# Relative tables in wider matmuls with their splits on ScalarE and VectorE, logits turned and taken from raw rows, the last router's splits moved, two projection jobs swapped

### What is the reference?

```python
x = x + L0_conv(gn(x))   # linear attention along columns (w_qkv0) and along rows (w_qkv1), summed
x = x + L1_conv(gn(x))   # softmax attention with tables of relative positions, below
t = t + L2_attn(ln(t))
t = t + L2_ffn(ln(t))    # one of 8 experts, by argmax of the logits
t = t + L3_attn(ln(t))
t = t + L3_ffn(ln(t))    # 4 of 8 experts and a shared one

# L1_conv, the tables: for each query (h, w), 16 numbers along each axis
rel_h = jnp.einsum('bhwc,hkc->bhwk', rq, Rh)
rel_w = jnp.einsum('bhwc,wkc->bhwk', rq, Rw)
attn = attn + rel_h[:, :, :, :, None] + rel_w[:, :, :, None, :]

# L2_ffn                                    # L3_ffn
logits = jnp.einsum('btd,ed->bte', x, Wg)   # gate = einsum(x, Wg) + routing_bias
selected = jnp.argmax(logits, axis=-1)      # top_k(gate, 4), softmax over the chosen
```

### Which lines change?

In `relative`, four units (axis, tile of features) over all tokens replace eight, with 128 columns of queries to a matmul. ScalarE evicts each bank once, as float32, and makes both bfloat16 casts from there; VectorE makes both subtractions; GpSimd has no work. The six loads of the first relative stack stand behind the spills. In `normalise` for a router the logits come out as 8 rows by 256 tokens and are transposed back; with `raw` (fourth sublayer) raw rows are transposed and multiplied, and the logits are corrected by mean and deviation at the end; with `halves` (sixth) ScalarE casts and VectorE subtracts the tokens' halves there, and not in `route`. The routing bias is loaded in the normalisation. The row job of the first sublayer comes before the column job.

```diff
 def relative(...)
-        UNITS = [(half, axis, t) for half in range(2) for axis in range(2) for t in range(KD)]
-        PER_BANK = 8
+        UNITS = [(axis, t) for axis in range(2) for t in range(KD)]
+        HALVES = 2 * len(UNITS)
...  sync
-                    if c == SLOTS:
-                        for s in spilled:
-                            sp.wait_ge(s, 16)
-                        for i in range(6):
-                            stacks.load_rel(sp, scr_r, 0, i)
-                for s in spilled:
-                    sp.wait_ge(s, 16 * len(UNITS) // SLOTS)
+                for i, s in enumerate(spilled):
+                    sp.wait_ge(s, 16 * (2 if i < SLOTS - 1 else 1))
+                for i in range(6):
+                    stacks.load_rel(sp, scr_r, 0, i)
+                sp.wait_ge(spilled[SLOTS - 1], 32)
...  tensor
-                    for g in range(2):
-                        if c >= SLOTS:
-                            pe.wait_ge(part1, 2 * (c - SLOTS) + g + 1)
-                        for i in range(PER_BANK):
+                    for g in range(4):
+                        if u >= 2:
+                            pe.wait_ge(ready, 4 * (u - 2) + g + 1)
+                        for i in range(4):
...  scalar
-                        act.activation(in_order(F[:, c % SLOTS, :], c, g), bank(c, g), ACT.Copy, scale=4.0).then_inc(ready, 1)
-                        act.activation(in_order(PT[:, c % SLOTS, 0, :], c, g), bank(c, g), ACT.Copy,
-                                       scale=4.0).then_inc(part1, 1)
+                def first_part(c):
+                    act.wait_ge(ready, 4 * (c // 2) + 4)
+                    if c >= SLOTS:
+                        act.wait_ge(spilled[c % SLOTS], 16 * (c // SLOTS))
+                    act.activation(PT[:, c % SLOTS, 0], rel_half(c), ACT.Copy).then_inc(part1, 1)
+                def second_part(c):
+                    act.wait_ge(rest1, c + 1)
+                    act.activation(PT[:, c % SLOTS, 1], R1[:, c % 2], ACT.Copy).then_inc(part2, 1)
+                for u, (axis, t) in enumerate(UNITS):
+                    for g in range(4):
+                        act.wait_ge(done, 4 * u + g + 1)
+                        if u >= 2:
+                            act.wait_ge(rest1, 2 * (u - 1))
+                        act.activation(in_order(u, axis, g), bank(u, g), ACT.Copy, scale=4.0).then_inc(ready, 1)
+                        if u and g % 2 == 1:
+                            second_part(2 * (u - 1) + g // 2)
+                    first_part(2 * u)
+                    first_part(2 * u + 1)
+                second_part(HALVES - 2)
+                second_part(HALVES - 1)
...  vector (last_part(c): PT[c, 2] = R1 - PT[c, 1], after part2)
-                    dve.tensor_copy(PT[:, c % SLOTS, 1], R1[:, c % 2]).then_inc(part2, 1)
+                for c in range(HALVES):
+                    dve.wait_ge(part1, c + 1)
+                    if c >= 2:
+                        last_part(c - 2)
+                        dve.wait_ge(part3, c - 1)
+                    dve.tensor_tensor(R1[:, c % 2], rel_half(c), PT[:, c % SLOTS, 0], ALU.subtract).then_inc(rest1, 1)
+                last_part(HALVES - 2)
+                last_part(HALVES - 1)
...
-            @block.gpsimd
-                    pool.tensor_tensor(R1[:, c % 2], F[:, c % SLOTS], PT[:, c % SLOTS, 0], ALU.subtract).then_inc(rest1, 1)

 def normalise(...)
+        src = X if gn or raw else U
...  tensor, logits(b)
-                    for t in (2 * b, 2 * b + 1):
-                        last = matmuls(pe, ps[:, 4, t * ROUTED:(t + 1) * ROUTED], lambda k: RT[:, k, t * P:(t + 1) * P],
-                                       lambda k: WG[:, k, :], KD)
+                    matmuls(pe, lt_bank(b), lambda k: WG[:, k, :], lambda k: RT[:, k, b * SEQ:(b + 1) * SEQ],
+                            KD).then_inc(logits_done, 1)
+                def turn_logits(b):
+                    pe.wait_ge(lt_ready, b + 1)
+                    for t in (2 * b, 2 * b + 1):
+                        last = pe.transpose(ps[:, 4, t * ROUTED:(t + 1) * ROUTED], LT[:, t * P:(t + 1) * P],
+                                            ident[0:ROUTED, 0:ROUTED])
...  scalar
+                        if halves is not None:
+                            act.activation(halves[:, 0, :, tokens], pair(b), ACT.Copy).then_inc(halved, 1)
+                        act.activation(RT[:, :, tokens], pair(b), ACT.Copy).then_inc(evacuated, 1)
+                        if wg is not None and b:
+                            copy_logits(b - 1)
+                        if b == IMAGES // 2:
+                            split_weights()
+                            if raw:
+                                root()
...  vector, behind the normalised rows
+                if halves is not None:
+                    for b in range(IMAGES):
+                        dve.tensor_tensor(halves[:, 1, :, tokens], RT[:, :, tokens], halves[:, 0, :, tokens],
+                                          ALU.subtract).then_inc(w_lo, 1)
+                for i, (raw_w, split) in enumerate(splits):
+                    dve.tensor_tensor(split[:, 1], raw_w[:], split[:, 0], ALU.subtract).then_inc(w_lo, 1)
+                if raw:
+                    link(dve.tensor_tensor(CM[:], MV[:, :, 0:1].to_broadcast(each), SW[:].unsqueeze(1).to_broadcast(each),
+                                           ALU.mult))
+                    dve.wait_ge(logits_turned, IMAGES)
+                    link(dve.tensor_tensor(CM[:], made, CM[:], ALU.subtract))
+                    dve.tensor_tensor(made, CM[:], RS[:].unsqueeze(2).to_broadcast(each), ALU.mult).then_inc(normed, 1)

 def route(...)
-                    sp.dma_start(BG[:], bias.partition_broadcast(P)).then_inc(loaded, 16)
-                    act.activation(G["x_split"][:, 0], RT[:], ACT.Copy).then_inc(x_hi, 1)
-                    pool.tensor_tensor(G["w_split"][:, 0, 1], G["w_raw"][:], G["w_split"][:, 0, 0], ALU.subtract).then_inc(w_lo, 1)
-                    pool.wait_ge(x_hi, 1)
-                    pool.tensor_tensor(XS[:, 1], RT[:], XS[:, 0], ALU.subtract).then_inc(x_lo, 1)

 the first sublayer
-            project(nc, G, "p0", [(W0, True, G["v0"], scr["q0"], scr["k0"]), (W1, False, G["U"], scr["q1"], scr["k1"])],
+            project(nc, G, "p0", [(W1, False, G["U"], scr["q1"], scr["k1"]), (W0, True, G["v0"], scr["q0"], scr["k0"])],
```

More of the change, by code:

```diff
@@ L106, in inverse_root, with normalise @@
     link(dve.tensor_tensor(r, r, t, ALU.mult))
-def normalise(nc, G, name, norm, loads=(), splits=(), rests=True, stats_there=False, wg=None, eps=1e-5):
+def normalise(nc, G, name, norm, loads=(), splits=(), stats_there=False, wg=None, raw=False, halves=None, eps=1e-5):
     X, U, RT, ident, ps = G["X"], G["U"], G["RT"], G["ident"], G["psum"]
@@ L131, in normalise @@
         w_loaded, w_hi, w_lo = ph.sem("w_loaded"), ph.sem("w_hi"), ph.sem("w_lo")
-        WG = ph.sbuf("wg", [P, KD, ROUTED]) if wg is not None else None
         if wg is not None:
-            wg_loaded, logits_done = ph.sem("wg_loaded"), ph.sem("logits_done")
-        src = X if gn else U
+            WG = ph.sbuf("wg", [P, KD, ROUTED])
+            LT = ph.sbuf("logits_t", [ROUTED, TOKENS])
+            wg_loaded, logits_done, lt_ready, logits_turned, halved = (
+                ph.sem(s) for s in ("wg_loaded", "logits_done", "lt_ready", "logits_turned", "halved"))
+            lt_bank = lambda b: ps[0:ROUTED, 5 + b % 2, 0:SEQ]
+        if raw:
+            ONES = ph.sbuf("ones", [P, P])
+            CM = ph.sbuf("centre", [P, TILES, ROUTED])
+            SW = ph.sbuf("wg_sum", [P, ROUTED])
+            ones_there, summed = ph.sem("ones_there"), ph.sem("summed")
+        src = X if gn or raw else U
         mean = (lambda t: ME[:, 0, t:t + 1]) if gn else (lambda t: MV[:, t, 0:1])
@@ L163, in logits @@
                     pe.wait_ge(evacuated, b + 1)
-                    for t in (2 * b, 2 * b + 1):
-                        last = matmuls(pe, ps[:, 4, t * ROUTED:(t + 1) * ROUTED], lambda k: RT[:, k, t * P:(t + 1) * P],
-                                       lambda k: WG[:, k, :], KD)
-                    last.then_inc(logits_done, 1)
-                if wg is not None:
-                    pe.wait_ge(wg_loaded, 16)
+                    if b >= 2:
+                        pe.wait_ge(lt_ready, b - 1)
+                    matmuls(pe, lt_bank(b), lambda k: WG[:, k, :], lambda k: RT[:, k, b * SEQ:(b + 1) * SEQ],
+                            KD).then_inc(logits_done, 1)
+                def turn_logits(b):
+                    pe.wait_ge(lt_ready, b + 1)
+                    for t in (2 * b, 2 * b + 1):
+                        last = pe.transpose(ps[:, 4, t * ROUTED:(t + 1) * ROUTED], LT[:, t * P:(t + 1) * P],
+                                            ident[0:ROUTED, 0:ROUTED])
+                    last.then_inc(logits_turned, 1)
                 for b in range(IMAGES):
-                    if wg is not None and b >= 2:
```

(97 more changed lines are left out.)

61 lines of the change are left out of this document (27 added, 34 removed).

### Where does the old version spend its time?

One profiled execution on the slowest core, in us unless ns is written; L12 is line 12 of the kernel. 1 busy time (PEld: TensorE's weight loads), 2 busy tenths in 40 slices (PEclk: granted clock), 3 DMA queues, 4 the chain that ended last, 5 costly groups with the idle time before them and its releaser, 6 DMA issues. The chain is left out here.

```text
span 1990.0 us, 39157 instructions
## 1 busy us (share of the span) xinstructions
PE 1583.8 (80%) x13340; PEld 1256.0 (63%) x13340; DVE 1238.6 (62%) x2421; ACT 799.4 (40%) x1613; POOL 790.9 (40%) x962
## 2 busy tenths in 40 slices
PE   4958867889998588854594799639987999999990
PEld 2536645857765255534353366438877999999990
DVE  4657756266646766744126888455664777777776
ACT  2311112634543143431122266422115777777770
POOL 1332113240002600130431510037885878787870
PEclk8979978589998688875797799759998999999995
DMA  2558915354304733239313632104116666666645
GB/s 92 175 181 213 197 27 158 127 137 117 107 1 135 173 79 74 45 105 301 95 49 95 183 100 78 41 2 146 65 65 223 230 221 221 228 217 233 211 150 211
DMA packets 286766, 274.03 MB, mean 138 GB/s; under 512 B 59034, under 2 KB 263677, under 8 KB 280959
## 3 DMA queue, kind: packets, MB, share of 16 engines
q1 hardware_dynamic: 214839, 222.00, 36.0%
q10 hardware_dynamic: 63072, 28.66, 5.8%
q0 software_dynamic: 8688, 21.16, 2.9%
HBM read 194.74 MB, written 79.35 MB: 138 GB/s over the span
## 5 line engine op out<-in xcount | busy, mean ns | idle before, releaser
L831 DVE TENSOR_REDUCE a_maxima<-psum 128x2 f32<-128x512 f32 x384 | 256.9, 686 | 129.2 <-PE psum L611 69.6
L89 PE MATMUL psum<-e_x_split,e_up_split 128*128 128x256 f32 x2340 | 311.9, 283 | 7.5 <-DVE e_x_split L1824 7.5
L796 ACT ACTIVATE a_probs<-psum 128x512 f32<-128x512 f32 x384 | 224.8, 598 | 230.4 <-PE psum L633 138.6
L89 PEld LDWEIGHTS psum<-e_x_split,e_up_split 128*128 128x128 f32 x2340 | 292.9, 189 | 7.9 <-DVE e_x_split L1824 7.9
L1868 POOL TENSOR_TENSOR e_up_split<-e_up_raw,e_up_split 128x512 fp32r<-128x512 f32 x195 | 252.8, 1297 | 90.0 <-ACT e_up_split L1790 88.2
L1760 PE MATMUL psum<-e_down_split,e_hidden_split 128*128 128x256 f32 x1170 | 173.5, 284 | 0.4 <-DVE e_hidden_split L1850 0.4
L1760 PEld LDWEIGHTS psum<-e_down_split,e_hidden_split 128*128 128x128 f32 x1170 | 152.4, 188 | 0.6 <-DVE e_hidden_split L1850 0.6
L1845 DVE TENSOR_TENSOR psum<-psum,e_silu 128x256 f32<-128x256 f32 x195 | 83.7, 429 | 106.8 <-ACT e_silu L1811 106.7
L1829 DVE TENSOR_TENSOR e_down_split<-e_down_raw,e_down_split 128x256 fp32r<-128x256 f32 x195 | 146.6, 752 | 0.0
L611 PE MATMUL psum<-s_k_stack,s_q_stack 96*128 96x256 bf16 x512 | 120.6, 291 | 29.3 <-DVEq L814 22.5
L1790 ACT ACTIVATE e_up_split<-e_up_raw 128x512 fp32r<-128x512 f32 x195 | 121.4, 624 | 20.7 <-DMA e_up_raw<-in_w_ffn 20.7
(11 more groups left out here) (245 smaller groups left out, 3243.5 us busy)
## 6 DMA issues: line engine op xcount, KB each, us to landing
e_up_raw<-in_w_ffn SPq DMA_DIRECT2D x39, 1280.0 KB, 7.4
e_down_raw<-in_w_ffn SPq DMA_DIRECT2D x39, 640.0 KB, 4.2
s_q_stack<-scr_q SPq DMA_DIRECT2D x192, 128.0 KB, 3.2
s_k_stack<-scr_k SPq DMA_DIRECT2D x140, 128.0 KB, 3.1
scr_q<-p_parts SPq DMA_DIRECT2D x40, 384.0 KB, 2.7
scr_k<-p_parts SPq DMA_DIRECT2D x40, 384.0 KB, 3.1
scr_x<-empty_row ACTq DMA_DIRECT2D x1, 10140.0 KB, 47.1
e_x_pack<-scr_x SPq DMA_DIRECT2D x39, 260.0 KB, 4.8
```

The source lines that it names most:

```text
L89: last = eng.matmul(out, lhs(a, k), rhs(b, k), start=i == 0, stop=i == len(terms) - 1)
L796: act.activation(PB[:, u % PR], st_bank(u), ACT.Exp, scale=0.25).then_inc(S["probs"], 1)
L831: dve.tensor_reduce(MX[:, u // 8, :, u % 8], s_bank(u), AX.X, ALU.max).then_inc(S["s_used"], 1)
```

### How fast was the old version?

| | |
|---|---|
| median of 3 runs | 1988.12 us (1985.87 to 1990.55) |
| the profiled execution: its own time, its span | 1991.96 us, 1990.0 us |
| busy share of the span: TensorE, VectorE, ScalarE, GpSimd | 80%, 62%, 40%, 40% |
| first projection: first turn of columns (L424) starts, first matmul starts | 31.16 us, 32.31 us |
| relative tables: first matmul, last VectorE operation ends, next phase's first work | 338.0, 400.3, 405.5 us |
| router norm of the fourth sublayer: first statistics, last matmul ends, router's first operation | 897.4, 926.4, 927.8 us |
| router norm of the sixth: first transpose, last matmul ends, router's first operation | 1281.6, 1308.3, 1309.8 us |
| last router: last operation ends, next phase's first work | 1344.2, 1345.7 us |

### What was expected?

The prediction put nearly all the gain in two stages where every engine waits for one chain, with TensorE pacing the tables. Terms 20 + 16 + 3 + 1 = 40 us; 1988 - 40 = 1948 us, range 1936 to 1962.

### Did it help?

The edit saved 2.5% of the run time.

The changed kernel took 1938.65 us (median of three, 1937.65 to 1939.35) against 1988.12 us: 49.5 us less, a ratio of 0.975 with a 95% interval of 0.9728 to 0.9773. The profiled execution of the changed kernel has a span of 1937.5 us, 52.5 us under the span before. One run of this document was slow: of the four runs of the kernel with narrow table matmuls one took 2236.00 us at a mean granted clock of 0.70, and it is left out of that kernel's time and ratio.

A forecast was written before the change was run, and what follows sets the result against it.

The forecast's parts named there:

- the tables: Relative tables: 64 matmuls of 128 columns, each no dearer than one of 64, replace 128; gain 20 us after late loads.
- GpSimd beside VectorE: Last router: without GpSimd's subtractions the comparison gives back 8.5, the addition 5.6, the bias wait 2.2; 16 us.
- the gain of the first projection: First projection: one turn of columns leaves the start, 1 us gained.
- the half clock taken for the norms: Other norm stage: at half clock the turned logits cost TensorE some 0.6 us more in each of eight images.
- The step about the price: Relative tables: the weight load is what costs, so 128-column matmuls stay at 0.43 us each, 64 taking 27 us.
- the next limit: Relative tables: ScalarE comes close to the limit, some 8 us a unit along the other axis against 6.8 on TensorE.
- The late stack loads: End of the relative tables: six loads of the first stack now stand behind the last spills; 5 of 25 us lost.
- The 2.2 us for the early bias: Last router: the wait for the bias gives back 2.2 us, inside the 16 us gain.
- Up to 1 us of loss: Last normalisation: the turned logits lengthen it by up to 1 us, counted inside the 16 us.
- 3 us of gain in the other: Other norm stage: transposes start 9 us earlier without waiting for statistics, less the turned logits and a tail; 3 us.
- The way to a slower kernel: Tables' wider matmuls cost twice as much, TensorE's 55 us stay, loads and logits add time: about 1990 us; slower 0.02.

### Why the prediction held, and where it was wrong

The forecast was 40 us less and a time of 1948 us, in a range of 1936 to 1962. The change took 49.5 us off, 1988.12 to 1938.65 us. For the tables and for GpSimd beside VectorE the mechanism was right; the gain of the first projection was far too small and missed its cause; the half clock taken for the norms did not last; and one loss was not foreseen. That the sum still came near is partly luck: in the traces the first projection gave 13.4 us more than its term, and the third attention took 8.6 us back.

**Main cause: half as many table matmuls.** The step was that the weight load sets the cost of a 64-column matmul, so that 64 matmuls of 128 columns cost no more each, and the stage falls by 20 us. It fell by 24.1 (67.7 to 43.6 us). With the matmuls made narrow again in the changed kernel and nothing else, TensorE went from 23.25 us back to 54.83 and the kernel took 1967.53 us. So the width is worth 30.2 us of the stage (73.8 against 43.6), and the rest of the new arrangement, measured with narrow matmuls, costs 6.1. The step about the price holds at the same clock: while 0.50 was granted, the records of the 128-column matmuls start 0.213 us apart, as those of the 64-column ones do. The term was sized with half of the clock: 27 us of matmuls were expected at 0.50, and the granted clock averaged 0.91 over the 23.25 us that they took. It helped only the first axis (0.112 us a record at 1.00). In the second axis, where the queries of one matmul lie 16 elements apart, a record took 0.218 us at 1.00; no run changed that distance, so it is not shown to be the reason. ScalarE was named as the next limit, and the last subtraction ended 35 us after the first matmul where 37 were expected. The late stack loads cost 3.3 us between the last subtraction and the next phase's first matmul (8.7 against 5.4), where 5 were expected.

**GpSimd beside VectorE in the last router.** The step was that two small VectorE operations (5.91 and 9.71 us) take their time from GpSimd's subtractions and that 16 us come back once these are gone. The router shrank by 16.1 us, and the operations to 0.29 and 1.22 us. With the subtractions put back on GpSimd the kernel took 1951.86 us, 13.2 more than the changed one (12.1 in the traces, from the norm's last statistics to the shared expert), and the operations 8.10 and 9.71 us. The 2.2 us for the early bias are part of that only because GpSimd is idle: beside it the addition started at once and lasted longer by as much.

The Trainium skill, page "SBUF — State Buffer", section "Who interferes with whom", says that a VectorE instruction with two SBUF inputs contends with a GpSimd instruction that reads SBUF. By that rule the trace with the subtractions on GpSimd agrees: the addition ends as the GpSimd subtraction ends, at 1284.3 against 1284.2 us.

**The failed step: "In the first projection one turn of columns (1 us) leaves the start."** That stage gained 14.4 us. The prediction looked at the order of the jobs and passed over the second thing that the change does there, in a part that the shortened diff leaves out: SyncE issues all four spills of a step before the stack loads, and no longer a pair of loads behind each spill. Moving the loads alone, in the kernel before, took 13.1 us off by the medians (1975.58 us) and 14.8 us in the traces up to the first product of the linear attention; swapping the jobs alone took nothing off (ratio 1.0008, 0.9986 to 1.003). In the kernel before VectorE waited 30.5 us for spills that were issued between loads and landed beside them, since it reuses the spilled buffers in the next step; with the loads behind, 4.4 us. TensorE had been done since 117 us, and the last split ended at 135.6. That tail was in the trace before, in plain view between the last matmul and the next phase.

**The norms.** Up to 1 us of loss was expected from the turned logits in the last router's norm, and 3 us of gain in the other. They gained 3.8 and 5.0. In the last one, ScalarE's first eviction had stood behind the cast of a weight that was still loading, and TensorE had waited 6.43 us; the change puts the cast in the middle, and most of the gain is put down to that from the traces, without a run of its own. Making the logits tile by tile again put the clock back to 0.50 but cost only 1.3 us of the stage and nothing of the time that can be measured (1935.01 us). In the other norm, part of the early start was lost again: TensorE waited 4.12 us for the small gate weight, whose load is issued at the phase's start. The step that failed here was that the clock would stay at half and the logits cost 0.6 us more in each image: the granted clock was 0.53 from 869 to 882 us but 1.00 from 882 to 890, and a transposed image and its logits then took 1.8 us, where one had taken 2.5 in the kernel before.

**A loss that the prediction did not have.** The third sublayer's attention, which the diff does not touch, took 8.6 us more. Its first two copies on VectorE took 4.61 us instead of 1.22 because GpSimd's memsets of the same stack now began together with the first copy and no longer behind it. Making the memsets wait for the copies brought the attention back by 7.9 us and the changed kernel to 1927.07 us.

The Trainium skill states in the same section of "SBUF — State Buffer" that a VectorE copy can run in a mode that takes a port pair shared with GpSimd, and that the one that starts first holds it and the other fully blocks. The traces agree in sign: before, the copy was first and took 1.22 us while a memset took 1.14 instead of 0.16; after, the copy took 4.61 us beside memsets of 3.5 to 4.5 us each. There the profile has both starts within 0.02 us, which is too close to say from it who held the pair; the copy ended 1.1 us after the first memset (634.97 against 633.89 us), about its own length when alone.

The way to a slower kernel that the prediction named, wider matmuls at twice the price, did not come up: a 128-column one took 0.36 us on average (23.25 us for 64, most of them at full clock) against 0.43 for a narrow one at half clock, and 0.43 at half clock itself.

### What carries over to other kernels?

Where a matmul costs the same with twice as many columns, as here with 64 and 128 at half clock, halve the number of matmuls by streaming more columns, even if the eviction becomes longer. Where one queue issues both the stores that free a buffer and loads that nobody needs yet, put the stores first, and look for a tail between the last matmul and the next phase. Do not run long GpSimd elementwise work or memsets beside a chain of small VectorE operations; after any change, look also at untouched stages for a race that fell the other way.

### What did the runs show of the hardware?

- A fully busy TensorE stayed at half clock: 128 matmuls of 64 columns kept it busy for 54.83 and 54.85 of 55 us at a granted clock of 0.50 (1.2 GHz), in two different arrangements of the other engines. With 64 matmuls of 128 columns the clock was 0.50 for the first 4 us and then 1.00, on average 0.91 over 24 us. In the last router's norm it was 0.50 over 23 us with the logits made by 8 columns behind each load, and 0.78 with 256 columns behind a load of 8.
- At half clock the records of these float32 matmuls start 0.213 us apart with 64 columns and with 128. At full clock those with 128 columns were 0.112 us apart in one axis and 0.218 us in the other, for the same shapes; the second axis reads its queries 16 elements apart, and the other engines' work beside it differs too.
- A VectorE addition of 128 numbers to a partition took 0.29 us alone, and 5.91 and 8.10 us beside one GpSimd subtraction of 8.29 us, by when it started; it ended with it each time.
- In the third attention the first matmul came 2.9 us after the phase's first memset in the kernel before and 10.0 us in the changed one, where VectorE's first copy began 0.4 us later and beside a GpSimd memset. With the memsets held back it came at 3.2 us, though the copy began as late.
